# Node stage of a graph layer: the layer norm split between VectorE, ScalarE and PSUM

**Profile.** One profiled execution on the slowest core, in us unless ns is written; L12 is line 12 of the kernel. 1 busy time (PEld: TensorE's weight loads), 2 busy tenths in 40 slices (PEclk: granted clock), 3 DMA queues, 4 the chain that ended last, 5 costly groups with the idle time before them and its releaser, 6 DMA issues.

```text
span 2070.5 us, 42321 instructions
## 1 busy us (share of the span) xinstructions
PE 1953.6 (94%) x11660; PEld 1517.4 (73%) x11660; DVE 1694.6 (82%) x4727; ACT 383.1 (19%) x725; POOL 1553.6 (75%) x1641
## 2 busy tenths in 40 slices
PE   6999999999999999999999999999999999999998
PEld 6877878777777777777777777777777777777776
DVE  6799898888888888888888888878888878878877
ACT  6522112111111111111111111111111111111111
POOL 6777777777777777777777777777777777777775
PEclk9999999999999999999999999999999999999999
DMA  7333323333333333333333333333333333333332
GB/s 202 84 71 71 73 70 74 73 75 74 73 72 75 74 73 74 74 73 73 75 73 72 76 73 73 73 76 73 73 75 73 72 75 74 72 74 75 72 74 59
DMA packets 161787, 158.45 MB, mean 77 GB/s; under 512 B 88722, under 2 KB 133686, under 8 KB 161754
## 3 DMA queue, kind: packets, MB, share of 16 engines
q0 software_dynamic: 77376, 132.17, 26.4%
q1 hardware_dynamic: 82088, 24.49, 5.4%
q10 hardware_dynamic: 2290, 1.44, 0.2%
HBM read 149.94 MB, written 8.03 MB: 76 GB/s over the span
## 4 chain that ended last, share of the span: by engine, by line
POOL 30%; issue 23%; PE 17%; DMA 16%; DVE 13%; POOLq 1%; ACTq 0%; ACT 0%; DVEq 0%; SPq 0%
POOL y L435 30%; DMA y<-table,idx 16%; PE ps_w L1014 5%; DVE msg L763 4%; DVE hot L782 4%; PE ps_h L1007 3%; DVE dot L757 3%; PE ps_s L1059 3%; PE ps_s L1061 3%; PE ps_w L969 1%; DVE dots L752 0%; PE ps_w L970 0%; POOLq L446 0%; PE ps_h L947 0%; ACT hid L504 0%
## 5 line engine op out<-in xcount | busy, mean ns | idle before, releaser
L435 POOL DMA_INDIRECT y<-table,idx x1580 | 1508.9, 955 | 484.0 <-issue 438.2
L1014 PEld LDWEIGHTS ps_w<-w_fc,hr 100*128 100x128 f32 x3224 | 515.2, 190 | 315.0 <-issue 315.0
L1014 PE MATMUL ps_w<-w_fc,hr 100*128 100x192 f32 x3224 | 634.2, 340 | 0.0
L556 ACT ACTIVATE hr<-ps_h 100x512 f32<-100x512 f32 x403 | 240.7, 597 | 1599.7 <-PE ps_h L1007 1599.7
L1059 PE MATMUL ps_s<-hot,msg 128*128 128x128 f32 x3216 | 453.9, 285 | 74.6 <-DVE msg L773 72.9
L1059 PEld LDWEIGHTS ps_s<-hot,msg 128*128 128x128 f32 x3216 | 402.3, 193 | 129.9 <-DVE msg L773 129.6
L1007 PE MATMUL ps_h<-rad,w_fc 10*100 10x512 f32 x806 | 443.6, 630 | 0.3 <-issue 0.3
L752 DVE TENSOR_TENSOR dots<-y,attr_sb 128x384 f32<-128x384 f32 x396 | 220.3, 556 | 262.7 <-DMA y<-table,idx 262.7
L1061 PE MATMUL ps_s<-hot,msg 128*128 128x128 f32 x3216 | 431.5, 278 | 0.0
L1061 PEld LDWEIGHTS ps_s<-hot,msg 128*128 128x128 f32 x3216 | 398.1, 195 | 0.0
L845 DVE TENSOR_TENSOR acc<-acc,ps_s 64x32 f32 (+1 forms) x1612 | 326.2, 202 | 48.8 <-PE ps_s L1061 3.8
(11 more groups left out here) (99 smaller groups left out, 606.6 us busy)
## 6 DMA issues: line engine op xcount, KB each, us to landing
y<-table,idx POOLq DMA_INDIRECT x1580, 2.8
rad<-in_radial SPq DMA_DIRECT2D x202, 40.0 KB
xres<-in_x SPq DMA_DIRECT2D x7, 560.0 KB, 6.0
out<-xres SPq DMA_DIRECT2D x49, 80.0 KB
table<-y SPq DMA_DIRECT2D x6, 560.0 KB
idx<-in_src SPq DMA_DIRECT2D x202, 4.0 KB
attr_sb<-in_attr SPq DMA_DIRECT2D x202, 16.0 KB
dst_i<-in_dst ACTq DMA_DIRECT2D x1, 808.0 KB, 7.3
```

Of the source, the lines that this page charges most:

```text
L435: nc.gpsimd.indirect_dma_start(out=y[:, j, t, :], out_offset=None, in_=table, in_offset=bass.IndirectOffsetOnAxis(ap=idx[:, j // HALF, col ...
L556: nc.scalar.activation(hr[:, s, :], ps_h[0:N_RADIAL, s, 0:GE], ACT.Relu, scale=K_RADIAL).then_inc(relu_done, 1)
L1014: ins = nc.tensor.matmul(ps_w[:, s, t, 0:NW], hr[:, s, t * P:(t + 1) * P], w_fc2[:, :], start=True, stop=True)
```

**Starting point.**

| what | value |
|---|---|
| median of 3 (lowest to highest) | 2079.38 us (2073.46 to 2081.75) |
| the profiled execution | 2072.26 us, its span 2070.5 us |
| busy: PE, DVE, POOL, ACT | 94%, 82%, 75%, 19% |
| first gather from the table starts | 64.51 us |
| first edge-stage matmul (L1007) on the chain of waits | 78.20 us |
| chain of waits from about 386 us on | gathers, their landing, and their issue |
| GpSimd clears near sums (L422) | 59.99 us, for 4.38 us |
| GpSimd scales the last weights (L414) | 15.54 us to 19.62 us |

**Reference program.**

```python
h = jnp.maximum(_layernorm(x, axis=-1), 0.0)      # x: 6250 nodes x 160
# _layernorm: (x - mean) / sqrt(var + 1e-5)
l0, l1 = _fctp_scalar_attr(x0, x1, a, W_l1_0, W_l1_1)   # linear map of h, times a per node
y0, y1 = l0[edge_src], l1[edge_src]               # 206250 edges
h2 = relu(edge_length_embedded @ W_fc1 * c1) * c2
w = h2 @ W_fc2 * c3                               # weights of each edge
m0, m1, m2, m3 = products of w, y and edge_attr
s = segment_sum(m, edge_dst)                      # for m0 to m3
out = x + linear(h) * a + linear(s) * a
```

**Patch.** The mean is subtracted by VectorE (`centre`), a unit of one or two blocks at a time, and TensorE transposes the centred rows. ScalarE applies relu while it copies the transposes out of PSUM; its 81 normalizing activations of the node stage are gone. The reciprocal deviation is multiplied with the node's factor (`scale_a`) and applied by `take` behind the linear map. GpSimd no longer scales the last weights nor clears the near part of the sums: ScalarE does both between the units of the ahead chunks, the clearing in 11 pieces. The ahead indices come in one DMA in place of eight, the first four ahead gathers stand in front of GpSimd's work on the destinations, and five loads of weights move to the sync queue. One of two passes of VectorE over the 128x1616 distances (`nearest`) is dropped, since the distances are now measured from the window's middle and one pass takes the largest absolute value.

```diff
             for c in range(CHUNKS):
                 load_x(c)
+                if c == 1:
+                    sp.dma_start(wself[:, :], w_self).then_inc(ld_w, 16)
+                    sp.dma_start(wselfz[:, :], w_self_z).then_inc(ld_w, 16)
+                    sp.dma_start(w_out[:, :, :], w_last).then_inc(ld_w, 16)
+                    sp.dma_start(w_fc1[:, :], wf1).then_inc(ld_w, 16)
+                    sp.dma_start(w_fc2[:, :], wf2).then_inc(ld_w, 16)
...
+            def gather_ahead(first, last):
+                for n in range(first, last):
+                    nc.gpsimd.indirect_dma_start(
+                        out=ahead_of(CHUNKS + n // AHEAD_CHUNK)[:, n % AHEAD_CHUNK, :], out_offset=None, in_=x_a,
+                        in_offset=bass.IndirectOffsetOnAxis(ap=ahead_idx[:, n:n + 1], axis=0),
+                    ).then_inc(ahead_rows[n // AHEAD_CHUNK], 16)
+
+            pool.wait_ge(ld_ahead, 16)
+            gather_ahead(0, T)
             pool.wait_ge(ld_dst, 16)
-            nc.gpsimd.tensor_copy(base_f[:, :], dst_i[0:1, 0:TILES:T]).then_inc(dst_step, 1)
+            nc.gpsimd.tensor_scalar(base_f[:, :], dst_i[0:1, 0:TILES:T], MIDDLE, None, ALU.add).then_inc(dst_step, 1)
             nc.gpsimd.tensor_copy(dst_rel[:, :], dst_i[:, :]).then_inc(dst_step, 1)
             nc.gpsimd.tensor_tensor(above[:, :], dst_i[0:1, 0:TILES:T], least[:, :], ALU.subtract).then_inc(order_step, 1)
-            pool.wait_ge(ld_w, 80)
-            for n, (part, scale) in enumerate(((wself[:, 0:MUL0], MUL0 ** -0.5), (wself[:, MUL0:P], MUL1 ** -0.5),
-                                               (wselfz[:, :], MUL1 ** -0.5), (w_out[:, 0:3, :], K_SUM),
-                                               (w_out[0:3 * MUL1, 3, :], K_SUM), (w_out[3 * MUL1:P, 3, :], K_SUM * K_DOT))):
-                nc.gpsimd.tensor_scalar(part, part, float(scale), None, ALU.mult).then_inc(w_end_scaled, 1)
-                pool.wait_ge(w_end_scaled, n + 1)
-            pool.wait_ge(ld_ahead, 16 * len(AHEAD_GROUPS))
-            for n in range(AHEAD):
-                nc.gpsimd.indirect_dma_start(
-                    out=ahead_of(CHUNKS + n // AHEAD_CHUNK)[:, n % AHEAD_CHUNK, :], out_offset=None, in_=x_a,
-                    in_offset=bass.IndirectOffsetOnAxis(ap=ahead_idx[:, n:n + 1], axis=0),
-                ).then_inc(ahead_rows[n // AHEAD_CHUNK], 16)
-            nc.gpsimd.memset(acc[:, :, 0:NEAR], 0.0).then_inc(zeroed, 1)
...
+            act.dma_start(ahead_idx[:, :], src_ahead).then_inc(ld_ahead, 16)
             act.dma_start(wl[:, :], w_lin).then_inc(ld_wnode, 16)
             act.dma_start(wlz[:, :], w_lin_z).then_inc(ld_wnode, 16)
             act.dma_start(a_sb[:, :], avec).then_inc(ld_a, 16)
             act.dma_start(dst_i[:, :], dst).then_inc(ld_dst, 16)
-            for n, g in enumerate(AHEAD_GROUPS):
-                act.dma_start(ahead_idx[:, n * T:(n + 1) * T], src[:, g * T:(g + 1) * T]).then_inc(ld_ahead, 16)
-            act.dma_start(wself[:, :], w_self).then_inc(ld_w, 16)
-            act.dma_start(wselfz[:, :], w_self_z).then_inc(ld_w, 16)
-            act.dma_start(w_out[:, :, :], w_last).then_inc(ld_w, 16)
-            act.dma_start(w_fc1[:, :], wf1).then_inc(ld_w, 16)
-            act.dma_start(w_fc2[:, :], wf2).then_inc(ld_w, 16)
-            act.wait_ge(consts, 3)
...
-            def normalize_ahead(c, b):
-
-                at = first_of(c) + b
-                row = ahead_of(c)[:, b, 0:C]
-                nc.scalar.activation(row, row, ACT.Relu,
-                                     bias=shift[:, at:at + 1], scale=rstd[:, at:at + 1]).then_inc(hid_done, 1)
-
-            def chunk(c, units, following):
-
-                def move(u):
+            def clear_near(piece):
+                lo, hi = piece * P, min((piece + 1) * P, NEAR)
+                nc.scalar.activation(acc[:, :, lo:hi], ones[:, 0:1].unsqueeze(2).to_broadcast([P, 4, hi - lo]), ACT.Copy,
+                                     scale=0.0).then_inc(zeroed, 1)
+
+            def scale_last(n):
+                part, scale = ((wself[:, 0:MUL0], MUL0 ** -0.5), (wself[:, MUL0:P], MUL1 ** -0.5),
+                               (wselfz[:, :], MUL1 ** -0.5), (w_out[:, 0:3, :], K_SUM),
+                               (w_out[0:3 * MUL1, 3, :], K_SUM), (w_out[3 * MUL1:P, 3, :], K_SUM * K_DOT))[n]
+                nc.scalar.activation(part, part, ACT.Copy, scale=float(scale)).then_inc(w_end_scaled, 1)
+
+            def chunk(c, units, following, beside=()):
+                for u in range(NU):
                     lo, hi = units[u]
                     act.wait_ge(tr_done, c * NU + u + 1)
+                    if not (isinstance(c, int) and c == 0 and u < 2):
+                        act.wait_ge(node_mm, c * NU + u - 1)
                     nc.scalar.activation(hid_t[:, u % 2, 0:hi - lo, :], ps_h[:, u % 2, 0:(hi - lo) * 2 * P].rearrange("p (b k) -> p b k", k=2 * P),
-                                         ACT.Copy).then_inc(hidt_done, 1)
-
-                for u in range(NU):
-                    if u < NU - 1:
-                        for b in range(*units[u + 1]):
-                            if units is UNITS:
-                                normalize(c * CHUNK + b, b)
-                            else:
-                                normalize_ahead(c, b)
-                    elif following:
-                        act.wait_ge(norm_done, c + 2)
-                        for b in range(*following[0]):
-                            if following is UNITS:
-                                normalize((c + 1) * CHUNK + b, b)
-                            else:
-                                normalize_ahead(c + 1, b)
-                    move(u)
+                                         ACT.Relu).then_inc(hidt_done, 1)
                     if u == 0 and following:
                         deviation(c + 1, following[-1][1])
-
-
+                    for piece in beside[u::NU]:
+                        piece()
+
+            act.wait_ge(consts, 4)
             nc.scalar.activation(early[:, :], eps[:, :], ACT.Sqrt)
             deviation(0, CHUNK, True)
-            act.wait_ge(norm_done, 1)
-            for b in range(*UNITS[0]):
-                normalize(b, b)
-            with act.Fori(0, CHUNKS - 1) as c:
+            chunk(0, UNITS, UNITS)
+            with act.Fori(1, CHUNKS - 1) as c:
                 chunk(c, UNITS, UNITS)
+            act.wait_ge(ld_w, 80)
             chunk(CHUNKS - 1, UNITS, AHEAD_UNITS)
+            beside = [functools.partial(clear_near, n) for n in range(NEAR_PIECES)] + [functools.partial(scale_last, n) for n in range(6)]
+            each = -(-len(beside) // AHEAD_CHUNKS)
             for c in range(CHUNKS, NODE_CHUNKS):
-                chunk(c, AHEAD_UNITS, AHEAD_UNITS if c < NODE_CHUNKS - 1 else None)
+                chunk(c, AHEAD_UNITS, AHEAD_UNITS if c < NODE_CHUNKS - 1 else None, beside[(c - CHUNKS) * each:(c - CHUNKS + 1) * each])
+            act.wait_ge(norm_done, CHUNKS)
...
             def aggregate(c):
                 dve.wait_ge(bn_done, first_of(c) + chunk_size(c))
                 if c > 0:
-                    dve.wait_ge(norm_done, c)
+                    dve.wait_ge(std_done, c)
+                    dve.wait_ge(norm_done, min(c, CHUNKS))
+                    dve.wait_ge(centred, c * NU)
                 for b in range(chunk_size(c)):
                     ins = nc.vector.bn_aggr(mean_var[:, b, :], stats[:, b, :])
                 ins.then_inc(aggr_done, 1)
@@ -656,32 +654,49 @@
                 at = slice(first_of(c), first_of(c) + n)
                 nc.vector.reciprocal(rstd[:, at], std[:, 0:n]).then_inc(rstd_done, 1)
                 dve.wait_ge(rstd_done, c + 1)
-                nc.vector.scalar_tensor_tensor(shift[:, at], mean_var[:, 0:n, 0], -1.0, rstd[:, at], ALU.mult, ALU.mult).then_inc(norm_done, 1)
+                if c < CHUNKS:
+                    nc.vector.tensor_tensor(scale_a[:, at], rstd[:, at], a_sb[:, at], ALU.mult).then_inc(scale_done, 1)
+                    nc.vector.scalar_tensor_tensor(shift[:, at], mean_var[:, 0:n, 0], -1.0, rstd[:, at], ALU.mult, ALU.mult).then_inc(norm_done, 1)
+                else:
+                    nc.vector.tensor_tensor(scale_a[:, at].unsqueeze(2), rstd[:, at].unsqueeze(2), ahead_of(c)[:, 0:n, C:C + 1], ALU.mult).then_inc(scale_done, 1)
+
+            def centre(c, u):
+
+                lo, hi = units_of(c)[u]
+                dve.wait_ge(aggr_done, c + 1)
+                if c < CHUNKS:
+                    if c > 0:
+                        dve.wait_ge(tr_done, (c - 1) * NU + u + 1)
+                    to, rows = hid[:, lo:hi, :], xres[:, c * CHUNK + lo:c * CHUNK + hi, :]
+                else:
+                    to = rows = ahead_of(c)[:, lo:hi, 0:C]
+                nc.vector.tensor_tensor(to, rows, mean_var[:, lo:hi, 0:1].to_broadcast([P, hi - lo, C]), ALU.subtract).then_inc(centred, 1)
 
             def take(c, u):
 
```

(73 more changed lines are left out.)

**Forecast.** Gathers were taken to bound the edge stage at an unchanged rate, and VectorE the node stage, ending near 80 us. With the edge start within a few microseconds, 2079 us was predicted, range 2070 to 2088; no full sum was given.

**After the run.** Run time went up by 0.65%.

| kernel | median | lowest to highest | runs |
|---|---|---|---|
| before | 2078.11 us | 2073.25 to 2081.75 us | 6 |
| changed | 2093.34 us | 2082.67 to 2096.90 us | 6 |

The ratio is 1.0065, with a 95% interval of 1.0038 to 1.0093: slower by 0.4% to 0.9%. The profiled execution of the changed kernel took 2082.67 us (span 2080.9 us), the fastest of its six; that of before has a span of 2070.5 us. The two traces therefore show 10.4 us of the 15.2 us between the medians.

The account below looks back on a forecast made before the run.

Parts of the forecast that it names:

- the first one: Edge stage, nearly 2,000 us: gathers pace it, 1508.9 us busy plus 438.2 us of issue; the change leaves that rate alone.
- only the start of the edge stage can move the end: Edge stage: the end follows TensorE's start, 78.20 us before, about one for one; GpSimd waits some 10 us.
- The step that ScalarE's full load would move to VectorE: Node stage: about 38 us of normalizing leaves ScalarE; VectorE, with about 70 us of work, becomes the bound.
- The cost of the subtractions: Node stage, VectorE: 44 subtractions, 37 at 0.47 us and seven at 0.3 us, 19.5 us in all.
- That start: Start of the edge stage on TensorE, 78.20 us before: claimed to stay within a few microseconds.
- The forecast of about 80 us: Node stage: about 70 us of VectorE work from 6.5 us on, at 95% busy, ends near 80 us.
- The step that an earlier first gather buys nothing: Start of the edge stage: GpSimd's 4.38 us clearing vanishes, but an earlier first gather alone gains nothing.

**Why the prediction was wrong.**

The forecast was no change (2079 us, at most 2088 us); the kernel took 2093.34 us against 2078.11 us, a ratio of 1.0065, and 2082.43 us with a ratio of 1.0044 in a second series.

The step that failed is the first one: that nothing in the change touches the pace of the gathers, so that only the start of the edge stage can move the end. That step rested on the gather loop being the same in both kernels, and the pace was touched all the same. The main cause of the loss is that the change lets GpSimd issue its first four gathers at 4 us, ahead of its work on the destinations. With this order every one of the 1,580 gathers from the table comes 4 to 6 ns later after the one before it: 1.2574 to 1.2587 us from gather to gather against 1.2531 us. Over a stage that is one long row of gathers this is 7 to 9 us. With these four gathers alone put back behind the work on the destinations, and all the rest of the change in place, the kernel took 2074.95 us, a ratio of 1.0005 (0.9994 to 1.0017), and the interval was 1.2519 us. Six traces with the early gathers have 1,268 to 1,273 gathers between 400 and 2000 us, with a median of 953 to 957 ns for one gather; five without them have 1,278 to 1,280, with 946 to 949 ns. The arithmetic alone (ratio 1.0003) and the indices in one load alone (0.9987) left the shorter interval as it was, and up to seven more instructions on GpSimd (1,271 and 1,272 gathers) left the longer one. The early gathers alone, put into the kernel before, were not run, so whether they need another part of the change beside them is open.

Why four gathers at that place slow all later ones was not found. In the changed kernel the four early gathers themselves still take 946 ns. Those behind the work on the destinations take 953 ns, from the node stage on (14 steps from 16.50 to 34.11 us, 1.2579 us each, against 30 steps from 21.40 to 59.00 us, 1.2533 us each, before) to the end, so it is not contention in one stage. Whether it is a state that GpSimd keeps, or where code or descriptors come to lie in such a program, no run here tells apart. With the clearing moved back to GpSimd one trace had an interval of 1.2631 us. It is of the slowest of four executions, and its gathers took 957 ns already before the clearing, so the clearing is not shown to be the reason.

The node stage came out nearly as forecast. The step that ScalarE's full load would move to VectorE held: between 50 and 60 us ScalarE fell from 9.56 to 4.55 us of 10, VectorE rose from 8.27 to 9.76 us. The cost of the subtractions was forecast as 19.5 us and measured as 19.8 us. With all but one column of the subtraction left out, the edge stage started 4.8 us earlier, more than the 3 us by which two traces of the kernel before differ, and the time fell by 4.4 us. This shows both that VectorE paces the stage and that the end follows TensorE's start. That start was forecast to stay within a few microseconds: it was 81.92 us against 78.20 us in one pair of traces, 82.18 us against 81.16 us in the pair on one chip. The forecast of about 80 us was low by 2 us. With the clearing on GpSimd the start was 81.14 us, but with that spread of 3 us this does not tell where the 2 us come from.

The step that an earlier first gather buys nothing held as well: it came 4.3 us earlier, and GpSimd then waited 7.01 us for VectorE's first messages.

The interval explains the direction and most of the size, but not all of the first measurement. Its 7 to 9 us, put on the forecast, give 2086 to 2088 us. The traced execution of the first series, 10.4 us longer than that of the kernel before, took 2082.67 us; the other five took 2092 to 2097 us, and no trace shows what they spent the further 10 us on (two more executions took 2081.69 and 2091.44 us). In the later runs the changed kernel was at 2081.99 to 2085.11 us. So of the 15.2 us between the first two medians about 5 us stay open, and the 0.44% of the second series is the better measure of what was explained.

Between 400 and 2000 us GpSimd is busy 946 to 958 ns for each gather, and the idle time between two gathers is 305 ns in every kernel, so the difference lies in the busy part. The Trainium skill, "GPSIMD Engine Reference", section "When to use GPSIMD", says that a DMA issued from GpSimd has its descriptors generated by two of that engine's cores; the trace agrees in that each gather keeps the engine busy. The Trainium skill, "DMA: Bandwidth & Descriptors", section "Terms", says that these descriptors are written to rings in SBUF; whether such a ring has to do with the longer interval, no run here shows.

**What to carry to other kernels.**

Where one engine issues 1,580 like instructions in a row, its interval is the kernel's time: 4 ns of it are 7 us, more than the whole arithmetic of the change moved. So first compare the interval over a long undisturbed stretch (count of instructions in a fixed window) between the traces of before and after, even if the change doesn't touch that loop. And when a change mixes an arithmetic part with small moves of order and loads, measure them apart: here the arithmetic was worth nothing, and a move of four gathers by 10 us cost 0.4%.

**What the runs showed of the hardware that was not expected.**

- The interval of GpSimd's indirect DMAs differs between programs whose gather loop is the same: 1.2509 us with the arithmetic alone, 1.2531 us before, 1.2574 to 1.2588 us with the early gathers. In the two kernels that were traced twice it repeats from one series of runs to the next (1,278 and 1,278 gathers in 1,600 us for before; 1,272 and 1,273 for the changed kernel). The 1.2631 us with the clearing on GpSimd too stands on one trace, of the slowest of four executions.
- Within the changed kernel's trace the time of one indirect DMA steps up once: 946 ns for the four ahead of the work on the destinations, 953 ns behind it and from then on.
- The start of the edge stage differs by 3 us between two traces of the same kernel (78.20 and 81.16 us), so one pair of traces does not measure a node stage to better than that.
- Relu on the copy out of PSUM costs nothing for 128x512: 589 ns with it and without it (37 copies each). The seven copies of 128x256 took 383 ns with it and 365 ns without.
- Two parts of the change shortened the interval a little: the arithmetic (1.2509 us, ratio 1.0003) and the indices in one load (1.2520 us, ratio 0.9987, 0.9977 to 0.9997).
